# Deformable convolution and spectral filter kernel: bilinear weights in PSUM, corner sums as one reduction

**Profile.** One profiled execution on the slowest core, in us unless ns is written; L12 is line 12 of the kernel. 1 busy time (PEld: TensorE's weight loads), 2 busy tenths in 40 slices (PEclk: granted clock), 3 DMA queues, 4 the chain that ended last, 5 costly groups with the idle time before them and its releaser, 6 DMA issues.

```text
span 552.1 us, 10983 instructions
## 1 busy us (share of the span) xinstructions
PE 437.8 (79%) x4444; PEld 333.4 (60%) x4444; DVE 312.0 (57%) x755; ACT 263.5 (48%) x597; POOL 330.0 (60%) x295
## 2 busy tenths in 40 slices
PE   4838832329564996699989999966999599989997
PEld 3415422318453775477858777866677377867775
DVE  4979657585848574837483554897565736040000
ACT  3113411105330886167736555543688076735554
POOL 1006778878877778777877787878878771000000
PEclk9877975559886999699989999997999699989999
DMA  6958899423223322323333323332332331000000
GB/s 153 174 171 257 259 272 346 122 88 95 87 87 106 96 87 87 105 87 96 95 105 90 106 77 98 96 93 91 97 105 86 98 97 39 2 10 1 2 1 10
DMA packets 46543, 57.61 MB, mean 104 GB/s; under 512 B 16555, under 2 KB 36915, under 8 KB 46494
## 3 DMA queue, kind: packets, MB, share of 16 engines
q0 software_dynamic: 13824, 37.77, 22.5%
q1 hardware_dynamic: 25781, 16.70, 10.9%
q10 hardware_dynamic: 6888, 2.46, 2.4%
HBM read 54.59 MB, written 6.78 MB: 111 GB/s over the span
## 4 chain that ended last, share of the span: by engine, by line
POOL 53%; PE 19%; issue 15%; DVE 5%; DMA 4%; SPq 2%; ACT 0%; POOLq 0%
POOL G L262 53%; PE bank L852 13%; PE bank L865 3%; DMA corner_table<-padded 2%; DMA off_bias<-in_L_conv_mask_b_dram 1%; PE bank L885 1%; DMA padded<-n_uT 1%; SPq L222 1%; SPq L226 1%; DMA G<-corner_table,idx 1%; DVE G L437 0%; PE bank L875 0%; PE bank L802 0%; PE bank L792 0%; DVE sil L450 0%
## 5 line engine op out<-in xcount | busy, mean ns | idle before, releaser
L262 POOL DMA_INDIRECT G<-corner_table,idx x288 | 327.4, 1137 | 128.3 <-issue 87.4
L640 ACT ACTIVATE u_conv<-bank,f_scale 64x256 f32<-64x256 f32 x384 | 179.9, 468 | 94.7 <-PE bank L852 88.4
L852 PE MATMUL bank<-filt,u_hi 128*128 128x258 f16 x1152 | 199.7, 274 | 1.3 <-ACT u_conv L640 0.7
L852 PE MATMUL bank<-filt,u_lo 128*128 128x258 f16 x576 | 157.1, 273 | 0.0
L437 DVE TENSOR_TENSOR G<-G,wts 128x2304 f32<-128x2304 f32 x32 | 82.0, 2562 | 78.8 <-DMA G<-corner_table,idx 78.8
L852 PEld LDWEIGHTS bank<-filt,u_hi 128*128 128x128 f16 x1152 | 104.1, 96 | 35.0 <-issue 12.2
L865 PE MATMUL bank<-u_conv,mixw 128*64 128x128 f32 (+1 forms) x1280 | 86.3, 266 | 0.5 <-issue 0.5
L865 PEld LDWEIGHTS bank<-u_conv,mixw 128*64 128x64 f32 x1280 | 61.7, 142 | 21.4 <-issue 21.0
L852 PEld LDWEIGHTS bank<-filt,u_lo 128*128 128x128 f16 x576 | 55.2, 96 | 9.5
L813 PE MATMUL bank<-ident_swap,u_tok 128*128 128x128 f32 x32 | 10.0, 403 | 60.8 <-DVE u_lo L472 60.8
L813 PEld LDWEIGHTS bank<-ident_swap,u_tok 128*128 128x128 f32 x32 | 6.2, 242 | 64.0 <-DVE u_lo L472 63.1
(11 more groups left out here) (157 smaller groups left out, 400.3 us busy)
## 6 DMA issues: line engine op xcount, KB each, us to landing
filt<-filter_rows SPq DMA_DIRECT2D x16, 514.0 KB, 9.6
G<-corner_table,idx POOLq DMA_INDIRECT x288
corner_table<-padded SPq DMA_DIRECT2D x8, 544.5 KB
mixw<-in_x_dram SPq DMA_DIRECT2D x2, 512.0 KB, 5.7
filt<-in_L_ffn_M_phi_plus_dram SPq DMA_DIRECT2D x8, 128.0 KB, 6.0
filt<-n_L_ffn_M_phi_minus_dram ACTq DMA_DIRECT2D x8, 128.0 KB, 6.3
padded<-n_uT SPq DMA_DIRECT2D x16, 64.0 KB
out_dram<-o_sb ACTq DMA_DIRECT2D x8, 128.0 KB, 1.9
```

The costliest lines, as they stand in the source:

```text
L262: pool.indirect_dma_start(G[:, k, tap, :], None, table[bp], bass.IndirectOffsetOnAxis(ap=idx[:, q % 2, k, tap:tap + 1], axis=0)).then_inc( ...
L640: last = act.activation(u_conv[half, k % 2, b2], c, ACT.Copy, scale=f_scale[half, k:k + 1])
L852: last = pe.matmul(conv_ps[b2][:, 0:2 * NCOL].rearrange("c (t a) -> c t a", t=2), u[:, NJ * bp + j2, b2].rearrange("s p c -> s (p c)"), h, ...
```

**Timings so far.**

| what | before |
|---|---|
| median of 3 runs | 550.8 us (549.88 to 551.97) |
| the profiled execution: its own time | 553.92 us |
| span of its profile | 552.1 us |
| mean granted TensorE clock | 0.886 of full speed |
| busy: PE (matmul) | 437.8 us, 79% |
| busy: DVE (VectorE) | 312.0 us, 57% |
| busy: ACT (ScalarE) | 263.5 us, 48% |
| busy: POOL (GpSimd) | 330.0 us, 60% |
| chain that ended last | POOL 53%, PE 19%, issue 15%, DVE 5%, DMA 4% |

**Task.**

```python
# deformable convolution: four corners of nine taps for every pixel
val = ((1 - ly) * (1 - lx)) * gather(y0, x0) + ((1 - ly) * lx) * gather(y0, x0 + 1) \
    + (ly * (1 - lx)) * gather(y0 + 1, x0) + (ly * lx) * gather(y0 + 1, x0 + 1)
val = val * mask                                   # mask = sigmoid(conv(x))
out = einsum('bcthw,oct->bohw', val, w_flat)       # t: the nine taps
...
x = x + silu(batch_norm(out))
t = tokens(x)
t = t + spectral_filter(layernorm(t))              # 16 causal filters, mixing matrices per filter
```

**Patch.** PSUM has eight banks. Bank 7 becomes the home of `wts`, which was in SBUF. What used bank 7 moves: the second half's offsets to bank 4, the scales to bank 5, the transposed tokens to the free columns 256 to 383 of the two accumulator banks. In `weigh` the two additions of pairs of corners become one `tensor_reduce` over the four corners, and the wait for the transposes of the `V` before stands ahead of it.

```diff
-        wts = sb("wts", [P, 2, BLK, TAPS, 4])
...
-        val_ps, tail_ps, off_ps = bank[4:6], bank[6], bank[7]
-        tok_ps = off_ps
+        val_ps, tail_ps = bank[4:6], bank[6]
+        off_bank = (bank[7], bank[4])
+        scale_ps = bank[5]
+        wts = bank[7][:, 0:2 * BLK * TAPS * 4].rearrange("s (z k t n) -> s z k t n", z=2, k=BLK, t=TAPS)
+        tok_ps = [a[:, 256:256 + P] for a in acc_ps]
...
-                    src = off_ps[:, 256 * b2:256 * b2 + 256].rearrange("s (m g n) -> s g m n", m=4, g=2)
+                    src = off_bank[bp][:, 256 * b2:256 * b2 + 256].rearrange("s (m g n) -> s g m n", m=4, g=2)
...
                 link(dve.tensor_tensor(g, g, w, ALU.mult))
-                link(dve.tensor_tensor(G[:, k, :, 0:2 * C], G[:, k, :, 0:2 * C], G[:, k, :, 2 * C:4 * C], ALU.add))
                 if b2 == 0:
                     dve.wait_ge(val_turned, START + 2 * q + p)
-                dve.tensor_tensor(V[:, b2].rearrange("s (t c) -> s t c", c=C), G[:, k, :, 0:C], G[:, k, :, C:2 * C], ALU.add
-                                  ).then_inc(v_ready[b2], 1)
+                dve.tensor_reduce(V[:, b2].rearrange("s (t c) -> s t c", c=C), G[:, k].rearrange("s t (n c) -> s t c n", c=C),
+                                  AX.X, ALU.add).then_inc(v_ready[b2], 1)
...
-            dve.scalar_tensor_tensor(f_scale[:], off_ps[:, 0:K], 1.0 / U_SCALE, sig[:, 3, :], ALU.mult, ALU.mult
+            dve.scalar_tensor_tensor(f_scale[:], scale_ps[:, 0:K], 1.0 / U_SCALE, sig[:, 3, :], ALU.mult, ALU.mult
...
-                         tok_ps[:, 0:P]).then_inc(u_copied, 1)
+                         tok_ps[q % 2]).then_inc(u_copied, 1)
...
-            pe.wait_ge(off_copied, BP)
-            pe.matmul(off_ps[:, 0:K], ones[:], f_diag[:], start=True, stop=True).then_inc(f_scale_ready, 1)
+            pe.matmul(scale_ps[:, 0:K], ones[:], f_diag[:], start=True, stop=True).then_inc(f_scale_ready, 1)
...
-                pe.matmul(tok_ps[:, 0:P], u_tok[:], swap, start=True, stop=True).then_inc(u_turned, 1)
+                pe.matmul(tok_ps[r // 2 % 2], u_tok[:], swap, start=True, stop=True).then_inc(u_turned, 1)
```

More of the change, by code:

```diff
@@ L744, in turn_offsets @@
                             src = 256 * (1 - p) + P * (1 - j2)
-                            last = pe.matmul(off_ps[:, col:col + 64], off_ch[:, b2, src:src + P], fold, start=True, stop=True)
+                            last = pe.matmul(off_bank[bp][:, col:col + 64], off_ch[:, b2, src:src + P], fold, start=True, stop=True)
                 last.then_inc(off_turned, 1)
```

**Predicted.** GpSimd's issue of 288 gathers was taken to set the order, with TensorE full from 240 us. Of 54 us saved on GpSimd, 23 us by 240 us and 12 us later come out: 35 us, so 516 us, range 505 to 531.

**After the run.** Faster: a run takes 1.4% less time than it did.

| | before | after |
|---|---|---|
| median | 550.74 us (549.88 to 551.97) | 543.43 us (541.21 to 544.17) |
| ratio after to before | | 0.9859, 95% interval 0.9824 to 0.9894 |
| profiled execution: its time, its span | 553.92, 552.1 us | 541.21, 539.2 us |
| DVE busy | 312.0 us, 57% | 375.4 us, 70% |
| POOL busy | 330.0 us, 60% | 276.0 us, 51% |

The kernel is 1.4% faster: 7.3 us instead of the 35 us forecast. The medians are of four runs each. The profiled execution before took 3 us more than its median, so the two profiles lie 12.9 us apart and not 7.3. These are the page's groups after the change that answer to the earlier trace rows, and the engines' shares of the chain that ended last.

The account below looks back on a forecast made before the run.

Parts of the forecast that it names:

- 35 us forecast: Whole kernel: 23 us gained by 240 us plus about 12 us later, giving 516 us.
- The hold of GpSimd: Gathers during VectorE's multiply: a PSUM operand and one-operand sum end the standstill, 54 us less on GpSimd.
- The price of the reduction: Sum in `weigh`: the reduction takes the multiply's 2.56 us against 2.12 us for two adds, 0.4 us more per sum.
- Off the path while gathers bind: VectorE's sums: the reduction's extra 0.4 us each adds nothing to the time while gathers bind.
- The gain by 240 us: Up to 240 us: about three and a half blocks gathered, at 6.7 us each, worth 23 us.
- The 12 us of the second half: TensorE between 360 and 440 us: two more blocks make good about 12 of 17 us idle.
- The rival to the other side: Gathers and 32 sums: hold stays, reduction holds GpSimd too, 13 us more, 564 us; chance of slower 0.05.

**Why the prediction named the right mechanism and the wrong size.**

**Main cause of the measured outcome.** Moving the weights to PSUM freed GpSimd of all its holds, 327.4 to 273.3 us of gathers, and the reduction over four corners 64 elements apart took 4164 ns instead of the adds' 2116 ns, which filled VectorE and gave more than half of the gain back. With the weights in PSUM and the old adds the kernel took 532.94 us; with the reduction as well, 543.43 us; before the change about 551 us.

**The hold of GpSimd: right.** The prediction read from one meeting in the timeline that a gather stands still while VectorE reads two operands from SBUF, and forecast 54 us less on GpSimd. It was 327.4 - 273.3 = 54.1 us. One meeting was little to go by, but the rest of that trace bears it out: 31 recorded gathers began 0.15 to 1.26 us into the multiply, and each ended 0.81 to 0.83 us after it. With the reduction alone and the weights back in SBUF, gathers still averaged 1126 ns and the kernel took 555.72 us, 0.8% slower than before. The Trainium skill, page "SBUF — State Buffer", section "Who interferes with whom", states both halves: a VectorE instruction with two SBUF inputs contends with a GpSimd instruction that reads SBUF, and `tensor_reduce` never does on this chip. The trace agrees: with the weights back in SBUF a gather took 2.68 us at the multiply with two SBUF inputs and 0.95 us inside the reduction. The same section tells of a probe in which `tensor_tensor` did not stall a DMA. Here it stalled gathers that take their indices from SBUF, and the measurement decides.

**The price of the reduction: the step that failed.** The prediction took the multiply's 2.56 us for it, because it reads as many elements, and so 0.4 us more for each sum. It measured 4.16 us, 2.05 us more. The estimate counted elements and left out their order: the reduction's innermost step goes from corner to corner, 64 elements on. Summing four neighbours instead, which makes other sums of the same count, took 2553 ns, just the forecast, and the kernel 530.65 us. The step alone is not the whole reason, for pairs 64 elements apart took 1372 ns for half the elements; what makes the fours slow stays open. This one term is worth 12.7 us of the 27 us that were missing.

**"Off the path while gathers bind": the step that let the wrong price through.** The prediction put the reduction's extra time at nothing because VectorE stood waiting for gathers. That held only as long as gathers did bind, and the change took it away in part. After it no multiply waited for a gather (0.3 us of idle time ahead of all 32, 78.8 us before), and VectorE was busy 41.6 of the 44.2 us of pass 4, the first pass of the second half; with the sum at its forecast price that pass took 39.7 us. In pass 0, the first pass of the first half, the step held: with a sum over only two corners VectorE's work there fell from 41.6 to 30.0 us and the pass stayed at 44 us, because 36 gathers at 0.95 us, each with 0.30 us ahead of it, take GpSimd 45 us. So the 1.6 us by which each sum was dearer than forecast were paid elsewhere. Of the 11.6 us between the two profiles, 4.5 us lie in pass 4, 2.2 us in pass 5, 2.2 us before pass 0 and 2.7 us in the other passes.

**The gain by 240 us: nearly right.** The forecast of 23 us by 240 us, from where on TensorE is nearly full, assumed the forecast price. (By 240 us 137 gathers had begun, 3.8 blocks of 36, where the prediction counted about three and a half.) The stretch ends in the profile with the start of pass 3, the longest pass with 63.7 us. With the sum at the forecast price, pass 3 began at 262.5 instead of 282.6 us, 20 us earlier. In the kernel as changed it began at 266.7, 16 us earlier. These differences of profiles are somewhat too large: the profile with the sum at the forecast price is 24.5 us shorter than the one before, the median only 21.0 us.

**The 12 us of the second half: wrong.** TensorE's 17 us of idle time between 360 and 440 were taken for waiting for gathers that a faster GpSimd would make good. But during the long pass 3 the gathers run ahead, so pass 4 behind it was never short of them: 39.70 us before, and 39.74 us with the sum at its forecast price, with 10 us of idle TensorE in both. These are waits within pass 4 before, of VectorE for gathers and of TensorE for tokens (us, times, longest):

```profile
DVE G L437 <- DMA G<-corner_table,idx: 0.3, 1, 0.3
```
```profile
PE bank L813 <- DVE u_lo L472: 6.2, 2, 4.7
```

From the start of pass 3 to the end the run with the sum at its forecast price gained 4.4 us, not 12, all of it in pass 5, which went from 50.7 to 46.2 us. What TensorE waits for in pass 4 is the way of a block's values to its tokens. The steps show in the run with the sum over two corners only, where VectorE has time to spare (start us, length us, idle before it and who ended it), first on TensorE, then on VectorE:

```profile
359.77 0.79 PE L813 MATMUL bank<-ident_swap,u_tok 128*128 128x128 f32 x2 [4.75 <-DVE u_lo L473]
```
```profile
353.00 0.23 DVE L450 TENSOR_SCALAR expo<-expo 128x128 f32<-128x128 f32 x1 [2.07 <-ACT expo L607]
...
359.43 0.29 DVE L473 SCALAR_TENSOR_TENSOR u_lo<-u_tok,u_hi 128x128 f16<-128x128 f32 x1
```

VectorE itself has waited 2.07 us for ScalarE's exponential, then takes 6.7 us through a row of small dependent instructions, and TensorE stands idle for the last 4.75 us of them. Cutting the sum from 2553 to 1372 ns took 38 us of work off VectorE and brought only 530.65 - 527.81 = 2.8 us, so below 2.5 us the sum's length hardly counts. How much another place for the hosted steps would give was not tried.

**The rival to the other side: did not happen.** It had the hold stay with a PSUM operand and the reduction hold GpSimd too, for 564 us. Neither was seen: gathers average 949 ns. Its 0.4 us more for each sum rested on the same price of the reduction and was too low as well.

**What to carry to other kernels.**

When a hold is lifted from the engine that sets the order, price the work that the next engine gets in exchange as if it were on the path already, stage by stage, because after the change it may be. Ask too what the freed engine needs at its own pace: 45 us for a block's gathers stayed a floor under the first pass here. Price a reduction by the order in which it reads and not only by its count of elements; a transposing view is free to write down and need not be free to run. Two parts of one change can pull against each other: here the operand in PSUM took 3.3% off with the old adds, and the reduction put 2% back.

**What the runs showed of the hardware.**

- A gather that GpSimd begins 0.15 us or more after the start of a `tensor_tensor` of VectorE with two SBUF inputs stands still, and ends 0.81 to 0.83 us after that instruction (31 of 31 recorded before, beginning up to 1.26 us into it). The 29 that were already under way, or began within 0.01 us of its start, took 0.94 to 1.09 us. With one input in PSUM a gather that meets the multiply takes its usual 0.94 us. The PSUM operand cost the multiply nothing (2547 against 2562 ns).
- The holds count by the length of the instruction: with the long multiply freed, the adds of 1358 and 758 ns held the gathers up by 17 us in all.
- The reduction of 2304 elements into 576 took 4164 ns with a step of 64 elements in groups of four, and 2553 ns with neighbours. With the same step in groups of two it took 1372 ns for 1152 elements, about as long as the add of 1152 elements (1358 ns). So the step alone doesn't explain the loss, nor does the size of the group alone; what the four have that the two have not was not resolved.
